# Router logits from the projection itself, in a gated cross-attention and top-1 mixture-of-experts kernel

### Which function is being tuned?

```python
# x [4, 256, 128]; ctx [4, 256, 96]; 8 heads of 64; 8 experts, hidden 512; all float32
def reference(x, ctx, mask, g_xattn, g_ffn, ...):
    q, k, v = heads(layernorm(x) @ W_q), heads(ctx @ W_k), heads(ctx @ W_v)
    attn = softmax(where(mask, q @ k.T / 8, -big))
    x1 = x + tanh(g_xattn) * ((attn @ v) @ W_o + b_o)

    xn = layernorm(x1)                        # (x1 - mean) * rstd, no weights
    e = argmax(softmax(xn @ Wr + br))         # one expert for each token
    out = 0
    for i in range(8):                        # every expert adds its biases' output to all tokens
        xi = xn * (e == i)
        out = out + (relu(xi @ W1[i] + b1[i]) @ W2[i] + b2[i])
    return x1 + tanh(g_ffn) * out
```

### What does the change do?

Where before the normalised rows were multiplied by Wr, the logits now are rstd times (x1 times the router weights with their column means taken out), plus br, and x1 is the biased x plus `ntg` times the projection. The centred router weights are made once (a product with a centring matrix), Wo is turned once and multiplied by them, and the 8 columns that result stand behind Wo's 128; the projection then gives 136 columns. The part of x is turned and multiplied in the pipeline for each of the four batches. The logits are put together on VectorE and scaled by rstd there. The last batch is routed as a whole by the same function as the others; its rows are normalised by ScalarE with a scale and a shift that GpSimd makes, and its rows are sent when both blocks are done.

```diff
@@ -222,8 +230,10 @@
             here, done, ahead = 0 <= b < B, b >= 1, 0 <= b + 1 < B
             if k == 0:
                 uses += [("scores", ("values", b, 1)), ("maxima", ("max", b, 1))] if here else []
-            if k == 1:
-                uses += [("scores", ("xnT", b - 2)), ("maxima", ("logits", b - 2))] if b >= 2 else []
+            if k == 1 and b == 0:
+                uses += [("scores", ("centre",)), ("queries", ("woT",))]
+            if k == 1 and b >= 1:
+                uses += [("scores", ("xbT", b - 1))] + ([("queries", ("wo8",))] if b == 1 else []) + [("maxima", ("x8", b - 1))]
             if k == 2:
                 uses += [("scores", ("project", b - 1) if done else ("x",))] if here else []
                 uses += [("maxima", ("rank", b - 2))] if b == last else []
@@ -232,14 +242,14 @@
                 rank_first = 2 <= b < last
                 uses += [("scores", ("rank", b - 2))] if rank_first else []
                 uses += [("attend" if rank_first else "scores", ("values", b + 1, 0))] if ahead else []
-                uses += [("scores", ("xnT", b - 1)), ("maxima", ("logits", b - 1))] if b == last else []
+                uses += [("scores", ("xbT", b)), ("maxima", ("x8", b))] if b == last else []
             return uses
 
         def taken(t, part, by):
 
             return [use for after, use in misc_uses(t) if after == part and use[0] in by]
 
-        TAIL = [("rank", last - 1), ("totals",)]
+        TAIL = [("rank", last - 1), ("rank", last), ("totals",)]
         uses = [("mask",)] + [u for t in range(-LEAD, PAIRS) for _, u in misc_uses(t)] + TAIL
         turn = {u: n for n, u in enumerate(uses)}
 
...
@@ -477,16 +490,17 @@
                 if k == 3 and b >= 2:
                     send(b - 2)
 
-            for i in range(IB):
-                n = last * IB + i
-                pool.wait_ge(s["var_ready"], G + last + i + 1)
-                pool.tensor_tensor(rstd[:, n:n + 1], var_eps[:, n:n + 1], neg_half[:, 0:1], ALU.pow)\
-                    .then_inc(s["rstd_ready"], 1)
-                pool.wait_ge(s["rstd_ready"], G + last + i + 1)
+            at = last * IB
+            pool.wait_ge(s["var_ready"], G + last + IB)
+            pool.tensor_tensor(rstd[:, at:at + IB], var_eps[:, at:at + IB], neg_half[:, 0:IB], ALU.pow)\
+                .then_inc(s["rstd_ready"], 1)
+            pool.wait_ge(s["rstd_ready"], G + last + 1)
+            then_wait(pool.tensor_scalar(neg_mean[:, :], moments[:, at:at + IB, 0], -1.0, None, ALU.mult))
+            pool.tensor_tensor(shift[:, :], neg_mean[:, :], rstd[:, at:at + IB], ALU.mult).then_inc(s["shift_ready"], 1)
+            pool.wait_ge(s["shift_ready"], 1)
             send(last - 1)
-            for i in range(IB):
-                pool.wait_ge(s["slot_ready"], last + i + 1)
-                send_block(last * IB + i)
+            pool.wait_ge(s["xn_ready"], 2 * NB)
+            send(last)
             for k in range(TILES):
...
+            def keep_woT():
+                filled(act, "woT")
+                act.wait_ge(s["wq_lo_kept"], 1)
+                act.activation(woT, bank_misc[:, :], ACT.Copy).then_inc(s["misc_emptied"], 1)
...
             guess(PAIRS - 2)
             guess(PAIRS - 1)
+            act.wait_ge(s["shift_ready"], 1)
             for i in range(IB):
-                act.wait_ge(s["xnT_made"], i + 1)
-                act.activation(xnT[:, i, :], bank_pv[i][:, 0:P], ACT.Copy).then_inc(s["xnT_kept"], 1)
+                n = last * IB + i
+                act.activation(rows[:, n, D:2 * D], rows[:, n, 0:D], ACT.Identity, bias=shift[:, i:i + 1],
+                               scale=rstd[:, n:n + 1]).then_inc(s["xn_ready"], 1)
 
...
+            def centred_router():
+                filled(dve, "centre")
+                dve.tensor_copy(wr_c[:, :], bank_misc[:, 0:E]).then_inc(s["misc_emptied"], 1)
+
+            def router_in_wo():
+                filled(dve, "wo8")
+                dve.tensor_copy(wo_sb[:, :, D:D + E], bank_misc[:, 0:HP * E].rearrange("p (h e) -> p h e", e=E))\
+                   .then_inc(s["misc_emptied"], 1)
+
+            def keep_x_logits(b):
+                filled(dve, "x8", b)
+                dve.tensor_copy(x_logits[:, b * IB:(b + 1) * IB, :],
+                                bank_misc[:, 0:IB * E].rearrange("p (n e) -> p n e", e=E)).then_inc(s["misc_emptied"], 1)
+                emptied(dve, "x8", b)
+
+            def raw_logits(b, projected):
+
+                blocks = slice(b * IB, (b + 1) * IB)
+                return dve.scalar_tensor_tensor(out=raw[:, blocks, :], in0=projected, scalar=ntg[:, 0:1],
+                                                in1=x_logits[:, blocks, :], op0=ALU.mult, op1=ALU.add)
+
             def residual(b):
...
             def route(b):
 
                 two = [P, IB, E]
-                logits = bank_misc[:, 0:IB * E].rearrange("p (n e) -> p n e", e=E)
+                blocks = slice(b * IB, (b + 1) * IB)
                 weights = rank_w[:, None, :].broadcast_to(two)
-                filled(dve, "logits", b)
                 if b == 0:
                     dve.wait_ge(s["pool_step"], consts[0])
                     dve.wait_ge(s["ld_br"], 16)
-                dve.tensor_tensor(biased[:, :, :], logits, br_sb[:, None, :].broadcast_to(two), ALU.add)\
-                   .then_inc(s["misc_emptied"], 1)
-                emptied(dve, "logits", b)
+                dve.wait_ge(s["rstd_ready"], G + b + 1)
+                then_wait(dve.tensor_tensor(scaled[:, :, :], raw[:, blocks, :],
+                                            rstd[:, blocks, None].broadcast_to(two), ALU.mult))
+                then_wait(dve.tensor_tensor(biased[:, :, :], scaled[:, :, :], br_sb[:, None, :].broadcast_to(two), ALU.add))
...
@@ -834,10 +878,13 @@
                         take[what](*which)
                 if t >= 2 * HP and t % HP == 0:
                     norm(t // HP - 2)
+                    route(t // HP - 2)
                 if t == PAIRS - 1:
                     norm(last - 1)
                 if t >= 2:
                     normalise(t - 2)
+                if t == PAIRS - 1:
+                    route(last - 1)
                 for what, *which in after_scores:
                     if t >= 0 and what != "rank":
                         take[what](*which)
...
-            for i in blocks:
-                dve.wait_ge(s["rstd_ready"], G + last + i + 1)
-                dve.tensor_scalar(rows[:, at + i, D:2 * D], rows[:, at + i, 0:D], moments[:, at + i, 0:1],
-                                  rstd[:, at + i:at + i + 1], ALU.subtract, ALU.mult).then_inc(s["xn_ready"], 1)
-
-
...
+            then_wait(raw_logits(last, banks_s1[:, :, D:D + E]))
+            route(last)
+            place(last)
             cut()
 
...
@@ -1087,26 +1094,42 @@
 
             def project(b):
                 pe.wait_ge(s["norm_done"], HP * (b + 1))
-                pe.wait_ge(s["ld_wo"], 16)
+                emptied(pe, "wo8")
                 for ib in range(IB):
                     for hp in range(HP):
-                        mm = pe.matmul(bank_misc[:, ib * D:(ib + 1) * D], attnT[:, b % 2, hp, ib * P:(ib + 1) * P],
+                        mm = pe.matmul(bank_misc[:, ib * (D + E):(ib + 1) * (D + E)], attnT[:, b % 2, hp, ib * P:(ib + 1) * P],
                                        wo_sb[:, hp, :], start=(hp == 0), stop=(hp == HP - 1))
                 mm.then_inc(s["misc_filled"], 1)
 
-            def turn_xn(b):
+            def centre_router():
+                pe.wait_ge(s["ld_wr"], 16)
+                pe.wait_ge(s["pool_step"], centre_made[0])
+                pe.matmul(bank_misc[:, 0:E], centre[:, :], wr_sb[:, :], start=True, stop=True).then_inc(s["misc_filled"], 1)
+
+            def turn_wo():
+                pe.wait_ge(s["ld_wo"], 16)
+                for hp in range(HP):
+                    mm = pe.transpose(bank_misc[:, hp * P:(hp + 1) * P], wo_sb[:, hp, 0:D], ident[:, :])
+                mm.then_inc(s["misc_filled"], 1)
+
+            def wo_router():
+                emptied(pe, "woT")
+                emptied(pe, "centre")
+                for hp in range(HP):
+                    mm = pe.matmul(bank_misc[:, hp * E:(hp + 1) * E], woT[:, hp * P:(hp + 1) * P], wr_c[:, :],
+                                   start=True, stop=True)
+                mm.then_inc(s["misc_filled"], 1)
+
+            def turn_xb(b):
+                pe.wait_ge(s["xbo_done"], 1)
                 for k in range(IB):
-                    pe.wait_ge(s["xn_ready"], NB + b * IB + k + 1)
-                    mm = pe.transpose(bank_misc[:, k * P:(k + 1) * P], rows[:, b * IB + k, D:2 * D], ident[:, :])
+                    mm = pe.transpose(bank_misc[:, k * P:(k + 1) * P], x_sb[:, b * IB + k, :], ident[:, :])
                 mm.then_inc(s["misc_filled"], 1)
 
-            def logits(b):
-                emptied(pe, "xnT", b)
-                if b == 0:
-                    pe.wait_ge(s["ld_wr"], 16)
```

(86 more changed lines are left out.)

### What did one profiled run look like?

How to read it: one execution, slowest core, us unless ns; L and a number is a source line. 1 busy time by engine, 2 the same in 40 slices (tenths; PEclk the granted TensorE clock), 3 DMA queues, 4 the chain that set the end, 5 groups by cost and what they waited for, 6 DMA issues and landing times.

```text
span 151.9 us, 3521 instructions
## 1 busy us (share of the span) xinstructions
PE 136.2 (90%) x1203; PEld 112.5 (74%) x1203; DVE 89.9 (59%) x236; ACT 75.1 (49%) x185; POOL 65.4 (43%) x86
## 2 busy tenths in 40 slices
PE   5979868989999999999999899796959999999940
PEld 5958657758767877779666577485949999999940
DVE  0596985786658975789784675966711343433210
ACT  1545626667676466673647536201016555665700
POOL 7763003667863313333165333726400444554460
PEclk9999999999999999999999999999599999999995
DMA  4950000693945929669569450111143452000000
GB/s 125 234 151 0 5 1 0 221 289 120 325 103 195 306 74 310 165 165 286 144 195 289 99 184 0 37 39 69 69 121 115 136 137 85 9 25 29 19 0 0
DMA packets 20852, 18.52 MB, mean 122 GB/s; under 512 B 2915, under 2 KB 19088, under 8 KB 20836
## 3 DMA queue, kind: packets, MB, share of 16 engines
q1 hardware_dynamic: 18340, 15.94, 37.1%
q0 software_dynamic: 864, 1.58, 3.2%
q10 hardware_dynamic: 1632, 0.79, 2.1%
HBM read 8.10 MB, written 10.59 MB: 123 GB/s over the span
## 4 chain that ended last, share of the span: by engine, by line
PE 73%; DVE 9%; DMA 9%; issue 3%; ACT 2%; POOL 2%; SPq 0%; ACTq 0%; POOLq 0%
PE bank_pv L1080 9%; PE banks_s L1062 7%; PE banks_s L1232 5%; PE banks_s L1055 4%; PE bank_pv L1232 4%; PE bank_q L1248 4%; PE bank_misc L1248 4%; PE bank_misc L1093 4%; PE bank_pv L1084 4%; DMA wq_sb<-in_L_xattn_W_q_dram 3%; PE banks_s L1020 3%; PE banks_s L1024 3%; DVE maxima L708 2%; PE bank_misc L976 2%; PE bank_q L976 2%
## 5 line engine op out<-in xcount | busy, mean ns | idle before, releaser
L438 POOL TENSOR_TENSOR p_sum<-probs 128x512 f32<-128x512 f32 x16 | 20.7, 1291 | 41.8 <-ACT probs L563 35.9
L563 ACT ACTIVATE probs<-banks_s,mask_bias 128x512 f32<-128x512 f32 x32 | 21.3, 685 | 10.2 <-PE banks_s L1062 10.2
L708 DVE TENSOR_REDUCE maxima<-banks_s 128x4 f32<-128x1024 f32 x16 | 19.6, 1223 | 10.7 <-PE banks_s L1024 10.5
L1080 PE MATMUL bank_pv<-probs,v_sb 128*64 128x256 f32 x128 | 17.3, 392 | 0.0
L494 POOL DMA_INDIRECT out_dram<-a_place,probs x7 | 7.5, 1067 | 16.7 <-DVE a_place L936 16.7
L932 DVE COPY w_tile<-w_sb 128x516 f32 x15 | 6.4, 430 | 13.3 <-issue 7.9
L612 ACT ACTIVATE xsT<-banks_s 128x128 f32<-128x128 f32 x15 | 4.1, 277 | 20.0 <-PE banks_s L1222 20.0
L1080 PEld LDWEIGHTS bank_pv<-probs,v_sb 128*64 128x64 f32 x128 | 7.7, 136 | 4.5 <-ACT probs L563 0.4
L533 ACT ACTIVATE qk_hi<-bank_q 128x512 fp32r<-128x512 f32 x13 | 7.8, 598 | 5.3 <-PE bank_q L978 5.2
L702 DVE TENSOR_TENSOR qk_lo<-bank_q,qk_hi 128x512 fp32r<-128x512 f32 x13 | 8.9, 687 | 2.4 <-ACT qk_hi L533 2.1
L1055 PE MATMUL banks_s<-neg_rows,first_rows 64*128 64x512 f32 x32 | 8.0, 493 | 2.4 <-DVE maxima L708 1.4
(11 more groups left out here) (223 smaller groups left out, 339.4 us busy)
## 6 DMA issues: line engine op xcount, KB each, us to landing
routed<-pad SPq DMA_DIRECT2D x13, 642.5 KB, 6.8
w_sb<-in_L_ffn_W_dram SPq DMA_DIRECT2D x4, 768.0 KB, 6.9
rows<-routed SPq DMA_DIRECT2D x8, 128.5 KB, 2.1
w_sb<-in_L_ffn_W_dram SPq DMA_DIRECT2D x2, 512.0 KB, 5.5
probs<-routed SPq DMA_DIRECT2D x6, 128.5 KB, 2.2
x_sb<-in_x_dram SPq DMA_DIRECT2D x2, 256.0 KB, 4.7
ctx_sb<-in_ctx_dram ACTq DMA_DIRECT2D x2, 192.0 KB, 5.0
wq_sb<-in_L_xattn_W_q_dram ACTq DMA_DIRECT2D x1, 256.0 KB, 4.8
```

What stands on the lines that cost most here:

```text
L438: pool.tensor_tensor(p_sum[:, n % 2, :], probs[:, n % 2, 0, :], probs[:, n % 2, 1, :], ALU.add)\
L563: act.activation(probs[:, n % 2, jb, :].rearrange("p (k n) -> p k n", k=2), banks_s2[:, :, jb * S:(jb + 1) * S], ACT.Exp, bias=mask_bias[: ...
L708: dve.tensor_reduce(maxima[:, b, 2 * hp:2 * hp + 2, :].rearrange("p h n -> p (h n)"), banks_max(m)[:, :, :].rearrange("p k (n j) -> p (k n ...
L1080: pe.matmul(dst[DH * k:DH * (k + 1), 0:S], v_sb[:, b % 2, jb, h * DH:(h + 1) * DH], probs[:, n % 2, jb, k * S:(k + 1) * S], start=(jb == 0 ...
```

### What were the times without the change?

| | before |
|---|---|
| median of 3 runs | 154.62 us (154.17 to 154.82) |
| profiled execution | 153.7 us, span 151.9 us |
| busy, share of the span | TensorE 90%, VectorE 59%, ScalarE 49%, GpSimd 43% |
| chain that ended last | TensorE 73%, VectorE 9%, DMA 9%, GpSimd 2% |
| last batch's last row sent (issued) | 107.30 us into the span |
| first tile's rows back | 113.04 us |
| granted clock of TensorE | 1.00 from 87 to 106 us, 0.76 from 106 to 113, 0.95 from there to the end |

### What was predicted before the run?

The prediction took waits through TensorE to bound the kernel from about 20 to 82 us, then the last batch to set the end. It summed 154.62 + 3.4 added - 1.1 removed = 156.9 us, range 155.0 to 158.8.

### Did it help?

New time over old: 1.0583, so slower.

| | before | after |
|---|---|---|
| median | 154.44 us (153.71 to 155.03, 6 runs) | 163.42 us (161.95 to 164.09, 6 runs) |
| ratio | | 1.0583, 95% interval 1.0545 to 1.0621 |
| profiled execution | 153.7 us, span 151.9 us | 164.09 us, span 162.4 us |
| chain that ended last | TensorE 73%, VectorE 9% | TensorE 59%, VectorE 15% |

The kernel became 9.0 us slower, not 2.3.

The account below looks back on a forecast made before the run.

Parts of the forecast that it names:

- TensorE's added work: On TensorE ahead of the last batch: new transposes, products and wider projections, making +3.4 us with some 0.2 of bank waits.
- the allowance of 0.2 us for TensorE's waits at the shared PSUM bank: On TensorE ahead of the last batch: some 0.2 us of waiting for the shared bank, counted within the +3.4 us.
- A projection of 136 columns: On TensorE: each wider projection costs 0.12 us more, 0.36 for three in the loop.
- The gain of 1.1 us at the last batch: Time removed: the last projection some 0.6 us sooner and the last send 0.5 sooner, 1.1 us in all.
- Some 0.6 of it: VectorE's 1.21 us idle for batch 2's logits goes; with an added step and copy, last projection some 0.6 us sooner.
- The other 0.5: In the tail, GpSimd's four sends go back to back, the last starting at about 106.8, 0.5 us sooner.
- nearly 2 was forecast: In the tail: slots ready nearly 2 us sooner, but GpSimd's sends, 1.27 us apart, waited only 0.58 for them.
- some 1.6: GpSimd before its sends: one two-column power, 0.72 us instead of 1.22, then two new small operations, 0.6 together.
- The lower clock at the tiles: Warming products end sooner, TensorE idles longer before the tiles; a clock at half there would cost 1 to 2 us more.

### Why the prediction missed the size of the loss

**The main cause is waiting, not work.** The forecast was 156.9 us, slower because of TensorE's added work, and 163.42 us was measured, 9.0 over the kernel before. The step that failed first was the allowance of 0.2 us for TensorE's waits at the shared PSUM bank (`bank_misc`). TensorE waited there 2.01 us in step 1 of the pipeline for VectorE's 0.16 us copy of the centred router weights, and 0.95 us in step 5 for its copy of the eight columns of Wo times the router. A third wait, 1.06 us in step 9, had no term in the sum at all: the queries wait for a remainder (`qk_lo`) that VectorE now makes behind the routing of batch 0. That is 4.0 us in all. With the first copy given to ScalarE, and TensorE's instructions the same, the kernel was 5.2 us over the one before instead of 9.0; with the second copy given to ScalarE too, and the routing of batches 0 and 1 put back behind the remainder, 2.8. So 6.2 of 9.0 us came from these three orders, the lower clock behind the first wait included. The prediction asked what each engine does and not what stands ahead of the new copies in VectorE's queue. The Trainium skill says, on the page PSUM — Partial Sum Buffer, section "Engine vs sequencer instructions", that the queues of ScalarE, VectorE and GpSimd are strictly first in, first out; the trace agrees: the centred weights stood in the bank at 27.41 us, and VectorE copied them at 30.02, behind a normalisation that had waited for GpSimd and a row maximum of 1.22 us.

**The wait was paid in full.** In the kernel before, with nothing added but a wait of TensorE for VectorE's row maximum in step 1, TensorE stood idle for 2.2 us and the kernel became 2.5 us slower (ratio 1.0175, 1.0098 to 1.0251). Nothing behind step 1 took it up.

**A lower clock added to it, and the sum had no term for that.** In the changed kernel the granted clock was 0.63 behind the idle 2 us, which cost 1.1 us in the product with the values (2.56 us, before 1.44) and 0.5 in step 2. With the copy given to ScalarE the idle time and the low clock were both gone. In the kernel before with the wait alone, 2.2 us of idle time left the clock at 1.00; what decides between the two cases stays open.

**The work was there, but smaller than forecast.** TensorE's added work was forecast as 3.2 us, all but 0.1 of it in steps 0 to 10. With the two copies and the routing moved, and the three waits gone, these steps were 2.2 us longer than before, so the work cost 0.7 of what was forecast for it. The prediction added up whole rows, but TensorE's operations overlap: in step 5 two transposes, four products and two products took 0.44, 0.98 and 0.61 us on its timeline, and the step became 1.46 us longer once it held no wait. A projection of 136 columns cost 0.07 us more, not 0.12.

**The gain of 1.1 us at the last batch did not come.** Some 0.6 of it was to come from VectorE no longer waiting 1.21 us for the logits of batch 2. That wait went, but the tie test that took 0.35 us before took 1.29, as long as GpSimd's sum beside it, and scaling and one copy were added; from batch 2's projection to the last residual it took 12.77 us, not 12.50. The other 0.5 was to come from GpSimd's sends of the routed rows. The last slots were ready 4.88 us behind the last residual and not 6.21, so 1.3 us sooner where nearly 2 was forecast; that earlier slots would not help was right. But the first send came 1.84 us after the start of the power of the variances and not some 1.6, and the power itself waited for both variances. From the last residual to the last send it took 7.25 us, 0.07 less than before. That the work came out 0.9 us under its forecast and this gain 1.1 us under its own is luck: the two errors nearly cancel in the sum.

**The lower clock at the tiles was named, but left out of the sum.** The products on constants that keep TensorE at work ahead of the tiles took 3.34 us in the changed kernel and 4.97 before, and ended further ahead of the first tile. TensorE was idle for 4.11 us there, not 1.30, the granted clock of the first tile was 0.65, and the tiles took 1.3 us longer; with 28 products of the second kind and not 14 the clock was 1.00 there and the 1.3 us were gone from the trace. With the two copies and the routing moved as above, the same addition brought no measurable gain: 2.4 us over the kernel before with it, 2.8 without, and each of these is known only to about 1 us.

### What carries over to other kernels?

A new turn in a shared PSUM bank can cost TensorE whatever stands ahead of the emptying copy in the queue of the engine that makes it, so read that queue at that step before sizing the work itself. Give the copy to an engine that is free there, or place the turn where the queue is short: here one 0.16 us copy moved to ScalarE was worth 3.8 us. And when a producer at the end of a kernel is sped up, look at what the next engine in line still has to do: here the last slots were ready 1.3 us sooner, and the last send left 0.07 us sooner.

### What did the runs show of the hardware?

VectorE's operations with two inputs in SBUF stretched to the end of a GpSimd sum that ran beside them. GpSimd's timeline after, to be read beside two operations of VectorE, `r_u` of the softmax's sums (51.83, 1.44 us) and the tie test `ties` of the routing (69.75, 1.24 us):

```profile
51.72 1.27 POOL L451 TENSOR_TENSOR p_sum<-probs 128x512 f32<-128x512 f32 x1 [2.33 <-ACT probs L582]
...
69.69 1.27 POOL L451 TENSOR_TENSOR p_sum<-probs 128x512 f32<-128x512 f32 x1 [3.38 <-ACT probs L582]
```

Without such a neighbour `ties` took 0.17 us in the last batch (at 112.30) and `r_u` 0.43 us (at 107.86). The Trainium skill, on the page SBUF — State Buffer, section "SBUF: two separate sides", states that VectorE and GpSimd share a port pair as an exclusive lock, which a VectorE operation with two SBUF inputs needs while GpSimd reads SBUF; the trace agrees, since both operations end within 0.3 us of the sum. Where `r_u` began first, at 62.17 us in the kernel before, it took 0.43 us all the same, and GpSimd's sum, which began at 62.27, took 1.46 us and not 1.27.

The two stretches, 1.01 and 1.07 us, are about as long as TensorE's waits behind them, 0.95 us in step 5 and 1.06 in step 9. In the kernel with both copies given to ScalarE and the routing put back, `r_u` took 1.43 us in both these steps, and TensorE did not wait: the stretch cost time only where TensorE's next input stood behind it.

Two idle stretches of TensorE of nearly equal length had different consequences: in the changed kernel 2.01 us was followed by a granted clock of 0.63, and in the kernel before with a wait alone 2.21 us by 1.00.
